# Four row-by-row scans and linear attention: waits left out, loads issued at given rows, transposing products moved

## What was changed

- TensorE, VectorE: in the last two steps of scans 1 and 3 the high products of the last row come behind the low products of the row before it, and no filling product is made there. Scan 2's first state stands behind the first halves of the last two rows alone.
- VectorE and GpSimd: waits for the source row are left out but for the first step of a scan and the first row of a loaded piece; what stays stands ahead of the wait for the products. The full row has no wait of its own but for the last of scans 1 and 3, as the low state of the same row waited.
- The image is loaded in four pieces instead of three, and the loads of the later convolution weights, of the last piece of the image, of the constants and of the projections wait for given rows of scan 0.
- The copy of the folded output weights goes from VectorE to ScalarE, into step 3 of scan 2.
- The transposing products of scan 3 and their copies begin at step 20 instead of step 16, each four steps later.

```diff
--- before.py
+++ after.py
@@ -81,6 +81,9 @@
 LOW_TAPS = 3
 
 FILL = 128
+
+
+TURNED_AFTER = 2 * SLAB + SLAB // 2
 
 
 def columns(d):
@@ -216,7 +219,7 @@
         z_ps = bank[0:4]
         rows_of = slice(0, C), slice(C, P)
 
-        x_loaded = [sem(f"x_loaded{n}") for n in range(3)]
+        x_loaded = [sem(f"x_loaded{n}") for n in range(4)]
         w_loaded = [sem(f"w_loaded{k}") for k in range(SCANS)]
         consts_loaded, proj_loaded = sem("consts_loaded"), sem("proj_loaded")
         set_up, warm_ready = sem("set_up"), sem("warm_ready")
@@ -253,7 +256,7 @@
         fin_ready = [sem(f"fin_ready{n}") for n in range(len(STORES))]
 
 
-        X_PIECES = (CH, 4 * CH, H)
+        X_PIECES = (CH, 4 * CH, 10 * CH, H)
 
         def x_piece(row):
             return next(n for n, end in enumerate(X_PIECES) if row < end)
@@ -348,13 +351,22 @@
         @block.sync
         def _(sp):
             sp.dma_start(wts[:, 0], conv_w[0]).then_inc(w_loaded[0], 16)
-            for n, end in enumerate(X_PIECES[1:], 1):
-                first = X_PIECES[n - 1]
-                sp.dma_start(images[0][:, first:end, :], x[:, first:end, :]).then_inc(x_loaded[n], 16)
-            for k in range(1, SCANS):
-                sp.dma_start(wts[:, k], conv_w[k]).then_inc(w_loaded[k], 16)
+            for n in (1, 2):
+                here = slice(X_PIECES[n - 1], X_PIECES[n])
+                sp.dma_start(images[0][:, here, :], x[:, here, :]).then_inc(x_loaded[n], 16)
+            sp.wait_ge(row_done, rows(0, 5))
+            sp.dma_start(wts[:, 1], conv_w[1]).then_inc(w_loaded[1], 16)
+            sp.wait_ge(row_done, rows(0, 14))
+            here = slice(X_PIECES[2], X_PIECES[3])
+            sp.dma_start(images[0][:, here, :], x[:, here, :]).then_inc(x_loaded[3], 16)
+            sp.wait_ge(row_done, rows(0, 19))
+            sp.dma_start(wts[:, 2], conv_w[2]).then_inc(w_loaded[2], 16)
+            sp.wait_ge(row_done, rows(0, 33))
+            sp.dma_start(wts[:, 3], conv_w[3]).then_inc(w_loaded[3], 16)
+            sp.wait_ge(row_done, rows(0, 42))
             for to, of in ((cst[:, :], consts), (rows_cst[:, :, :], places)):
                 sp.dma_start(to, of).then_inc(consts_loaded, 16)
+            sp.wait_ge(row_done, rows(0, 52))
             for to, of in ((wqk[:, :, :], w_qk), (wv[:, :], w_v), (wo[:, :], w_o), (norm[:, :], norms)):
                 sp.dma_start(to, of).then_inc(proj_loaded, 16)
             sp.wait_ge(ones_ready, 2)
@@ -377,13 +389,6 @@
             def rest(k, s):
 
                 pool.wait_ge(high_ready, states(k, s))
-                if k == 0:
-                    pool.wait_ge(x_loaded[x_piece(s)], 16)
-                elif k == 2:
-                    pool.wait_ge(columns_turned, 4 * SLABS)
-                    pool.wait_ge(row_done, rows(1, STEPS))
-                else:
-                    pool.wait_ge(row_done, rows(k - 1, max(1, STEPS - s)))
                 nc.gpsimd.tensor_tensor(rest_ring[:, step_of(k, s) % RING, :], source_row(k, s), high_of(k, s), ALU.subtract)\
                     .then_inc(rest_ready, 1)
 
@@ -472,7 +477,10 @@
                 for _ in range(n):
                     nc.tensor.matmul(to[:, :], warm[:, 0:P], warm[:, :], start=True, stop=True)
 
-            def fill(k):
+            def fill(k, s):
+
+                if k % 2 and s >= STEPS - 1:
+                    return
 
                 nc.tensor.matmul(bank[6 if k == 2 else 7][:, 0:FILL], warm[:, 0:P], warm[:, 0:FILL], start=True, stop=True)
 
@@ -491,12 +499,14 @@
 
                 if s == 1:
                     pe.wait_ge(w_low_ready[k], 2 if k == 0 else TAPS)
+                if k % 2 and s == STEPS - 1:
+                    pe.wait_ge(high_ready, states(k, s))
                 pe.wait_ge(down_ready, states(*before_step(k, s)))
                 for d in TAP_ORDER:
                     to, of = columns(d)
                     nc.tensor.matmul(convolved(k, s)[:, to], w_low[:, k, d, :], down_of(*before_step(k, s))[:, of],
                                      start=False, stop=False, skip_group_check=True)
-                fill(k)
+                fill(k, s)
                 pe.wait_ge(low_ready, states(*before_step(k, s)))
                 for n, d in enumerate(TAP_ORDER):
                     to, of = columns(d)
@@ -545,13 +555,15 @@
 
 
 
-                    if s < STEPS:
+                    if s < STEPS - k % 2:
                         high_products(k, s + 1)
                     elif k % 2 == 0:
                         high_products(k + 1, 1)
                     low_products(k, s)
-                    if k == SCANS - 1 and s >= 2 * SLAB and s % SLAB in (0, 1):
-                        token_major(2 * (s // SLAB - 2) + s % SLAB)
+                    if k % 2 and s == STEPS - 1:
+                        high_products(k, STEPS)
+                    if k == SCANS - 1 and s >= TURNED_AFTER and (s - TURNED_AFTER) % SLAB < 2:
+                        token_major(2 * ((s - TURNED_AFTER) // SLAB) + (s - TURNED_AFTER) % SLAB)
                     if k == SCANS - 1 and s == STEPS - 1:
                         pe.wait_ge(spread_ready[0], 1)
                         members(0, 0, STAT_RUNS - 2)
@@ -725,18 +737,15 @@
         def _(dve):
             def wait_for_source(k, s):
 
-                if k == 0:
+                if k == 0 and x_piece(s) != x_piece(s - 1):
                     dve.wait_ge(x_loaded[x_piece(s)], 16)
-                elif k == 2:
-                    dve.wait_ge(columns_turned, 4 * SLABS)
-                    dve.wait_ge(row_done, rows(1, STEPS))
-                else:
-                    dve.wait_ge(row_done, rows(k - 1, max(1, STEPS - s)))
+                if k and s == 1:
+                    dve.wait_ge(row_done, rows(1, STEPS) if k == 2 else rows(k - 1, STEPS - 1))
 
             def high_state(k, s):
 
+                wait_for_source(k, s)
                 dve.wait_ge(high_done, step_of(k, s))
-                wait_for_source(k, s)
                 nc.vector.scalar_tensor_tensor(out=high_of(k, s), in0=convolved(k, s), scalar=0.0, in1=source_row(k, s),
                                                op0=ALU.max, op1=ALU.add).then_inc(high_ready, 1)
 
@@ -748,17 +757,21 @@
                                                in1=rest_ring[:, step_of(k, s) % RING, :], op0=ALU.max, op1=ALU.add)\
                     .then_inc(low_ready, 1)
 
+            def turned_half(s, pw):
+
+                r = row_of(1, s)
+                ph, jh = r % 2, r // 2
+                nc.vector.scalar_tensor_tensor(
+                    out=images[2][rows_of[ph], pw::2, jh], in0=convolved(1, s)[rows_of[pw], :], scalar=0.0,
+                    in1=source_row(1, s)[rows_of[pw], :], op0=ALU.max, op1=ALU.add).then_inc(row_done, 1)
+
             def new_row(k, s):
 
-                dve.wait_ge(conv_done, step_of(k, s))
-                wait_for_source(k, s)
+                if s == STEPS and k % 2:
+                    dve.wait_ge(conv_done, step_of(k, s))
                 if turned_by_dve(k, s):
-                    r = row_of(k, s)
-                    ph, jh = r % 2, r // 2
                     for pw in range(2):
-                        nc.vector.scalar_tensor_tensor(
-                            out=images[2][rows_of[ph], pw::2, jh], in0=convolved(k, s)[rows_of[pw], :], scalar=0.0,
-                            in1=source_row(k, s)[rows_of[pw], :], op0=ALU.max, op1=ALU.add).then_inc(row_done, 1)
+                        turned_half(s, pw)
                 else:
                     nc.vector.scalar_tensor_tensor(out=result_row(k, s), in0=convolved(k, s), scalar=0.0,
                                                    in1=source_row(k, s), op0=ALU.max, op1=ALU.add).then_inc(row_done, 1)
@@ -769,7 +782,7 @@
                     dve.wait_ge(x_loaded[0], 16)
                 else:
                     dve.wait_ge(columns_turned, 4 * SLABS)
-                    dve.wait_ge(row_done, rows(1, STEPS))
+                    dve.wait_ge(row_done, rows(1, STEPS) - 2)
                 nc.vector.tensor_copy(high_of(k, 0), images[k][:, 0, :]).then_inc(high_ready, 1)
 
             def first_low_state(k):
@@ -806,16 +819,21 @@
                     .then_inc(w_low_ready[0], 1)
             for k in range(SCANS):
                 if k == 2:
+                    low_state(1, STEPS - 1)
+                    turned_half(STEPS - 1, 0)
+                    dve.wait_ge(conv_done, step_of(1, STEPS))
+                    turned_half(STEPS, 0)
                     first_state(2)
+                    turned_half(STEPS - 1, 1)
                     first_low_state(2)
-                    dve.wait_ge(fold_done, 1)
-                    nc.vector.tensor_copy(fold[:, :], fold_ps[:, 0:HEADS * C]).then_inc(fold_ready, 1)
+                    turned_half(STEPS, 1)
                 for s in range(1, STEPS + 1):
                     if s < STEPS or k % 2 == 0:
                         high_state(k, s)
                     if s > 1:
```

(14 more changed lines are left out.)

## The program it belongs to

```python
def _dir_scan(x, K, reverse):
    if reverse:
        x = x[:, ::-1]

    def step(prev, cur):
        new = cur + jax.nn.relu(_row_conv(prev, K))
        return (new, new)
...
y = jnp.transpose(x, (0, 2, 3, 1))
y = _dir_scan(y, k_td, reverse=False)
y = _dir_scan(y, k_dt, reverse=True)
yt = jnp.swapaxes(y, 1, 2)
yt = _dir_scan(yt, k_lr, reverse=False)
yt = _dir_scan(yt, k_rl, reverse=True)
...
xn = group_norm(x, gn1_w, gn1_b)
qkv = conv1x1(xn, w_qkv)
q, k, v = jnp.split(qkv, 3, axis=1)
q, k, v = (to_tokens(q), to_tokens(k), to_tokens(v))
q = jax.nn.elu(q) + 1.0
k = jax.nn.elu(k) + 1.0
k_sum = k.sum(axis=2)
kv = jnp.einsum('bhnd,bhne->bhde', k, v)
qk_sum = jnp.einsum('bhnd,bhd->bhn', q, k_sum)
qkv_out = jnp.einsum('bhnd,bhde->bhne', q, kv)
out = qkv_out / (qk_sum[..., None] + EPS_ATTN)
...
out = conv1x1(out, w_out)
out = group_norm(out, gn2_w, gn2_b)
return out + residual
```

## Where the time went without the edit

| | before |
|---|---|
| time, median of 3 runs | 209.48 us (209.12 to 210.41) |
| profiled execution: its own time; its span (slowest core) | 209.2 us; 207.3 us |
| spans of the 8 cores | 204.3 to 207.3 us |
| TensorE products busy, share of the span | 184.7 us, 89% |
| VectorE; ScalarE; GpSimd | 147.4 us, 71%; 103.4 us, 50%; 88.5 us, 43% |
| L740, high state, VectorE, mean of one | 190 ns, x187 and x63 |
| L747, low state, VectorE, mean of one | 192 ns and 191 ns, x187 and x63 |
| L763, full row, VectorE, mean of one | 185 ns, x188 |
| share of the chain that ended last | TensorE 77%, VectorE 9%, "issue" 5%, DMA 5% |

### Its profile

One profiled execution on the slowest core, in us unless ns is written; L12 is line 12 of the kernel. 1 busy time (PEld: TensorE's weight loads), 2 busy tenths in 40 slices (PEclk: granted clock), 3 DMA queues, 4 the chain that ended last, 5 costly groups with the idle time before them and its releaser, 6 DMA issues.

```text
span 207.3 us, 11493 instructions; the slowest of 8 cores (204.3 to 207.3 us)
## 1 busy us (share of the span) xinstructions
PE 184.7 (89%) x4405; PEld 153.2 (74%) x4405; DVE 147.4 (71%) x842; ACT 103.4 (50%) x382; POOL 88.5 (43%) x311
## 2 busy tenths in 40 slices
PE   6779999999999999899999999999996899998910
PEld 1668999888888987688888888888876568954300
DVE  0755667777777667777777777777874787677963
ACT  3335666435777767333333333444443656982022
POOL 8345576548664443244344344343432201744030
PEclk9885899999999999879999999999995899997995
DMA  5980000000000000000000001211211000000005
GB/s 133 253 199 8 5 8 3 5 3 3 6 3 5 3 6 6 0 6 3 6 5 3 5 3 26 53 36 44 53 36 42 9 0 3 0 0 3 0 2 202
DMA packets 5942, 6.17 MB, mean 30 GB/s; under 512 B 1216, under 2 KB 4800, under 8 KB 5888
## 3 DMA queue, kind: packets, MB, share of 16 engines
q1 hardware_dynamic: 5744, 5.38, 10.2%
q10 hardware_dynamic: 144, 0.07, 0.1%
HBM read 3.02 MB, written 1.05 MB: 20 GB/s over the span
## 4 chain that ended last, share of the span: by engine, by line
PE 77%; DVE 9%; issue 5%; DMA 5%; ACT 1%; POOL 1%; DVEq 0%; SPq 0%
PE bank L486 27%; PE bank L503 15%; PE bank L497 14%; PE bank L477 8%; PE bank L630 3%; DMA low_high<-low_rows 3%; PE bank L693 3%; DMA image<-x 2%; PE bank L601 2%; PE bank L616 1%; PE bank L683 1%; PE bank L660 1%; DVE fin L958 1%; DVE agg L845 1%; DVE high_ring L740 1%
## 5 line engine op out<-in xcount | busy, mean ns | idle before, releaser
L497 PE MATMUL bank<-down_ring,w_low 128*128 128x32 f16 x1260 | 69.9, 177 | 0.0
L387 POOL TENSOR_TENSOR rest_ring<-image,high_ring 128x32 f32<-128x32 f32 x187 | 45.9, 245 | 55.7 <-DVE high_ring L740 53.8
L967 ACT ACTIVATE down_ring<-high_ring 128x32 f16<-128x32 f16 x189 | 43.0, 227 | 49.3 <-DVE high_ring L740 46.3
L486 PE MATMUL bank<-high_ring,w_high 128*128 128x32 f16 x945 | 55.2, 180 | 5.1 <-DVE high_ring L740 3.3
L477 PE MATMUL bank<-warm 128*128 128x128 f16 x252 | 55.9, 222 | 0.0
L503 PE MATMUL bank<-low_ring,w_high 128*128 128x32 f16 x945 | 54.2, 179 | 1.3 <-issue 1.2
L747 DVE SCALAR_TENSOR_TENSOR low_ring<-bank,rest_ring 128x32 f16<-128x32 f32 x187 | 35.8, 192 | 27.2 <-PE bank L503 14.8
L497 PEld LDWEIGHTS bank<-down_ring,w_low 128*128 128x128 f16 x1260 | 49.8, 97 | 0.0
L486 PEld LDWEIGHTS bank<-high_ring,w_high 128*128 128x128 f16 x945 | 36.4, 97 | 17.8 <-DVE high_ring L740 4.2
L503 PEld LDWEIGHTS bank<-low_ring,w_high 128*128 128x128 f16 x945 | 37.1, 97 | 2.4 <-DVE low_ring L747 0.2
L740 DVE SCALAR_TENSOR_TENSOR high_ring<-bank,image 128x32 f16<-128x32 f32 x187 | 35.6, 190 | 2.8 <-PE bank L486 1.5
(11 more groups left out here) (115 smaller groups left out, 205.2 us busy)
## 6 DMA issues: line engine op xcount, KB each, us to landing
wts<-conv_w SPq DMA_DIRECT2D x4, 320.0 KB, 9.8
image<-x SPq DMA_DIRECT2D x1, 768.0 KB, 8.2
out<-fin SPq DMA_DIRECT2D x3, 256.0 KB, 2.5
high_ones<-high_rows SPq DMA_DIRECT2D x14, 32.0 KB, 2.3
low_high<-high_rows SPq DMA_DIRECT2D x14, 32.0 KB, 2.5
low_high<-low_rows SPq DMA_DIRECT2D x14, 32.0 KB, 1.9
rows_cst<-places SPq DMA_DIRECT2D x1, 256.0 KB, 11.7
out<-fin SPq DMA_DIRECT2D x2, 128.0 KB, 1.9
```

What stands on the lines that cost most here:

```text
L387: nc.gpsimd.tensor_tensor(rest_ring[:, step_of(k, s) % RING, :], source_row(k, s), high_of(k, s), ALU.subtract)\
L486: last = nc.tensor.matmul(convolved(k, s)[:, to], w_high[:, k, d, :], high_of(*before_step(k, s))[:, of], start=n == 0, stop=False, skip_g ...
L497: nc.tensor.matmul(convolved(k, s)[:, to], w_low[:, k, d, :], down_of(*before_step(k, s))[:, of], start=False, stop=False, skip_group_chec ...
L967: act.activation(down_of(k, s), high_of(k, s), ACT.Copy, scale=1.0 / LOW_SCALE).then_inc(down_ready, 1)
```

## Expected

Two rings of dependences, about 0.58 us a period, were taken to pace the 252 row steps. Gains of 0.3 + 0.9 + 1.3 + 0.7 = 3.2 us from 209.48 us gave 206.2 us, between 203.6 and 208.3.

## Timing with the edit

The kernel now needs 2.5% less time.

The changed kernel takes 204.17 us (median of 4 runs, 204.0 to 204.81) against 209.47 us (209.12 to 210.41). The ratio is 0.9745, 95% interval 0.9705 to 0.9785: 5.3 us faster. Spans of its cores are 200.9 to 202.5 us in the profiled execution.

The account below looks back on a forecast made before the run.

Parts of the forecast that it names:

- the turn: From scan 1 to scan 2: fewer half rows ahead, last low states earlier, weight copy off VectorE; together 0.9 us gained.
- the transposing products: In scan 3 TensorE stalls 2.1 us for gathering transfers, other cores 0.8 to 1.2; starting four steps later gains 1.3 us.
- the waits: Covered waits left out in the row steps: met long before, so worth 0.3 us, up to 1.5 if VectorE spends issue time.
- the loads: TensorE's 1.2 us stop at 14.7 us while loads run, other such stops 0.4 us; spreading the loads gains 0.7 us.
- a ring of dependences: In the 252 row steps, products and VectorE's sums of high or low state set a period of about 0.58 us.
- The other side: Weight loads among the steps slow TensorE's fetches in six places by 0.4 us each, x lands 2 us late: 210.7 us.

## Afterwards

### Why the prediction was right on the direction and missed the main term

The forecast was 206.2 us, between 203.6 and 208.3, from a sum of 3.2 us; 204.17 us was measured, 5.3 us less than before. The way and the range held; the sum was 2.1 us short, and its largest miss is the term that turned out to be the main cause. That the time lies in the range is in part luck: the turn and the transposing products were counted with 2.2 us and are worth 0.7 us in the mean of the cores, the waits and the loads were counted with 1.0 us and are worth 3.1 us.

**The main cause**, the largest of several, is the removal of two instructions a step on VectorE, the covered waits. With as many put back into the changed kernel, for counters long met and with the late wait left on the operation, it took 206.39 us instead of 204.17, and 2.4 us more in the mean of the cores. They don't lengthen the plain step, which is 0.575 us with and without them. They bring VectorE to a stop of about 0.3 us at seven places in the scans (the steps of 0.96, 0.96, 0.86, 0.90, 0.90, 0.90 and 0.85 us on the core that the prediction was read from hold 2.3 us over seven plain ones), where it goes from one operation to the next with no wait that a profile shows ("issue"). In the kernel before, the steps with them took 0.84 to 0.97 us on every core; in the changed one the stops are gone. The loads issued at given rows are the second cause; alone they gave 1.35 us in the mean of the cores against 1.6 for the waits alone, and in the time of the slowest core even more than these, 1.7 against 1.1 us.

**The wait term was mis-sized: 0.3 us forecast, and up to 1.5 if VectorE spent issue time on them; 2.2 us measured in the time and 2.4 in the mean of the cores.** With the waits alone left out of the kernel before, 1.1 us came in the time (207.66 against 208.75 us) and 1.6 us in the mean, as TensorE's stop near 14 us grew there from 1.5 to 2.0 us in the mean. The 2.2 us compare times of two sessions; by the ratios to the kernel before in each (0.9892 and 0.9745) they are 3.1 us. The reading that a met wait takes nothing from a ring of dependences was right for the plain step. It was taken as an average over all steps, though the chain's rows of before had "issue" at 5% and single steps stood out. Regular distances of about 12.5 us between such steps (26, 38, 50 us) would have told: the pace of an instruction stream, not of the data.

That the stops belong to places in VectorE's instruction stream is seen in the traces. Counted over all that VectorE ran, its operations and the waits that are instructions of their own, the seven stops of the kernel before lie 256, 128, 256, 256, 128 and 384 instructions apart, on all eight cores alike: whole multiples of 128. With the waits put back they stand again at multiples of 128 from the first one. In the kernel whose plain step was 0.67 us (it had the late wait in the instruction ahead) the stops of 38 and 50 us come at the same counts, and so 14.7 us apart instead of 12.6: they keep to the number of instructions and not to the time.

That it is the loading of instructions which stops the engine there is argued and not shown. For it speak further counts: 751 instructions fewer and 6 packets fewer on q14, a queue that brings instructions and that brought 20 packets before at 0.16 MB, 8 KB each; with 492 put back it brings 18. The Trainium skill, "Vector Engine (DVE) Microarchitecture Reference", section 1.2, gives 64 bytes for an instruction; by that, as an estimate, a packet is 128 instructions, the unit of the distances counted. At six a step these are 21 steps, and 21 steps of 0.575 us are 12.3 us, near the distance seen. The Trainium skill, "Runtime: NRT & Kernel Launch", Instruction fetch mechanics, calls crossing from one block of instructions to the next "mostly hidden"; the trace agrees at four instructions a step, where VectorE shows no such stop, and at six it doesn't: 0.28 us show. Why four hide it and six don't, whether by fewer crossings or by more time ahead in each step, was not separated; nor was another place of the block ends within the step tried.

**The loads: 0.7 us forecast, 1.35 us in the mean of the cores and 1.7 us in the time with that part alone** (207.05 against 208.75 us, ratio 0.9914). The cause was named rightly. The profiled core's stop was 1.2 us, but the eight cores had 0.9 to 2.0 us, and with other edits up to 3.6; the slowest core is the one with a long one. The forecast took the one core's number and seems to have kept a 0.4 us stop of it, which did not come. It also left out the clock: from 16 to 24 us core 1 ran at a granted 0.62, with steps of 0.60 us; with the loads spread the slowest core shows 1.00 there, with steps of 0.575 us.

**The turn to scan 2: 0.9 us forecast with the last rows' order and the copy, 0.4 us measured there.** The longest distance between high states was 2.93 us and is 2.52. (The one before it rose from 1.02 to 1.08 us, and is 1.08 as well in the kernel with the waits out, the loads spread and the turn as before.) What failed is that the half rows taken from ahead of the first state were counted as gone; one of them came to stand ahead of the second high state, so that this state started at 82.41 us, 0.21 us after the end of its products; TensorE's products for the folded weights ran across the place.

**The transposing products: 1.3 us forecast; alone they gave nothing** (208.81 against 208.75 us, ratio 1.0004, 0.9979 to 1.0028). The stall was real on the profiled core, 2.1 us, and a step with such a stall (2.3 to 2.7 us) occurs on 5 of 32 cores without the change and on none of 32 with it. But the 0.8 to 1.2 us that the forecast gave to the other cores is not in the trace: there TensorE's products waited for the gathering transfers 0.2 to 0.5 us on five cores and not at all on two. The likely reason that nothing came of the change alone is that the time is that of the slowest of eight: as long as TensorE stops up to 3 us at 14 us on some core, taking away a stall of another core moves nothing. With the other parts in, this and the turn are worth 0.7 us together in the mean of the cores; 0.4 us of it is the turn's, by its distance of 2.93 and 2.52 us in the two kernels, and the rest was not tried apart.

**The other side**, that spread loads disturb TensorE again for 0.4 us in six places, came in one place on one core: on core 5 TensorE stood 0.35 us for "issue" at 42.9 us, while the last small loads were landing (the last at 43.02 us), and its step took 1.07 us.

```profile
42.91 0.17 PE L513 MATMUL bank<-low_ring,w_high 128*128 128x30 f16 x1 [0.35 <-issue]
```

The other place, at 23 us, shows on five cores, and there it is the load that lands late and no stop for "issue". The third weights, issued at row 19, land at 23.41 us on core 3, where ScalarE waits 0.57 us for them; their preparation then comes together, and GpSimd takes a piece of it ahead of the low state's input:

```profile
23.43 0.31 ACT L1016 ACTIVATE w_high<-wts 128x128 f16<-128x128 f32 x1 [0.57 <-DMA wts<-conv_w]
...
23.82 0.43 POOL L398 TENSOR_TENSOR w_rest<-wts,w_high 128x128 f32<-128x128 f32 x1 [0.89 <-ACT w_high L1016]
...
24.55 0.19 DVE L756 SCALAR_TENSOR_TENSOR low_ring<-bank,rest_ring 128x32 f16<-128x32 f32 x1 [0.80 <-POOL rest_ring L392]
```

The step there takes 1.20 us on that core, 0.6 us over a plain one, which the loads' gain paid.

### What to carry to other kernels

A wait that is long met cost no time in the plain step here and still cost an instruction; where an engine makes several small operations in 0.6 us, count its instructions a step, look for steps that are longer at regular distances, and count the instructions from one to the next. Of two waits on one operation, put the late one on the operation and the met one on the instruction ahead; the other way round cost 0.1 us a step here. When the time is that of the slowest of several cores, weigh a stall by how many cores have it: one that only the profiled core shows is worth little until the others' stops are gone.

### What was not expected of the hardware

- The order of two waits on one operation. With a wait for products in a separate instruction ahead of the high state, and a long-met one on the operation, the plain step took 0.67 us and the kernel 226.19 us; with the two exchanged the step took 0.575 us and the kernel 206.39 us, with the same number of instructions on VectorE. (Of the row's two waits one was another too, but both were long met in either kernel.) Of the 0.095 us, the high state's later start after its products is 0.06 to 0.07.
- On core 0 of the kernel of 226.19 us five high products took 0.32 us instead of 0.29. The kernel before had 0.32 us on core 1 at 8 to 12 us, where the granted clock was 0.57; but the windows of core 0 from 20 to 120 us give a granted clock of 1.00, and with the loads alone spread core 7 had 0.32 us at 9.8 us with 1.00 in its window. What makes the difference was not found. Five of the eight cores of the 226.19 us kernel show a mean granted clock of 0.73 to 0.81, and the plain step is over 0.64 us on all eight.
- TensorE's stop near 14 us was 0.2 to 3.6 us from core to core in one execution of one program (the kernel before with the waits out), and gone on all cores once the loads were spread. In the kernel before the loads moved 294 GB/s on core 1 from 10 to 12 us.
